# A windowed-attention plus MoE block on one core: q and k turned by VectorE block transposes and small SBUF-to-SBUF DMAs instead of by TensorE

### What is the reference?

```python
q = (x @ Wq.T).reshape(b, n, H, DH).transpose(0, 2, 1, 3)
kv = x @ Wkv.T
k = kv[..., :inner].reshape(b, n, H, DH).transpose(0, 2, 1, 3)
v = kv[..., inner:].reshape(b, n, H, DH).transpose(0, 2, 1, 3)
q = _l2norm(q) * q_scale
k = _l2norm(k) * k_scale
...
kw, vw = (look_around(kb), look_around(vb))          # own and previous block of 128
sim = jnp.einsum('bhnid,bhnjd->bhnij', qb * SCALE, kw)
sim = jnp.where(mask, sim, jnp.finfo(sim.dtype).min)
attn = jax.nn.softmax(sim, axis=-1)
o = jnp.einsum('bhnij,bhnjd->bhnid', attn, vw).reshape(b, H, n, DH)
o = o * gates[..., None]
return o.transpose(0, 2, 1, 3).reshape(b, n, inner) @ Wo.T
...
x = _layernorm(x + attention(x)); x = _layernorm(x + experts(x))
```

### What was edited?

The eight transposes of `turn_qk` and its PSUM use are gone. When VectorE has scaled both q and k of a group, it transposes every 32x32 block of the two inside the partitions (one instruction over 128x1024), and 16 DMAs of 32 KB per group, issued by SyncE, put the blocks in their place in a new SBUF tile. ScalarE then multiplies q by its scale in place (a new instruction) and copies the high parts from SBUF; VectorE takes the rest of q from SBUF, and the rest of k goes from VectorE to GpSimd. The tile `tq` exists once: a transpose waits until the other group's 16 DMAs have landed. The weights of the shared expert (`sh_raw`, 1 MB) are loaded behind the last attention step and no longer in step 2, as their place is taken. Some semaphores are merged.

```diff
 def turn_heads(s, g, first):                          # new, SyncE, for g = 0, 1 at the end of each step
+    sp.wait_ge(tq_s, 2 * s + g + 1)
+    settled(sp)
+    if not first:
+        sp.wait_ge(q_lo, 2 * s + g - 1)
+        settled(sp)
+        sp.wait_ge(k_lo, 2 * s + g - 1)
+        settled(sp)
...
+    for a in range(B):
+        for b in range(B):
+            sp.dma_start(qkT[b * R:(b + 1) * R, 1 - g, a, :, :, :].rearrange("p j h c -> p (j h c)"),
+                         tq[a * R:(a + 1) * R, b, :, :].rearrange("p j c -> p (j c)")).then_inc(qk_in[g], 16)
...
 def keys_low(u, g, upar):                             # new, GpSimd, both groups behind power(4 * s)
+    pool.wait_ge(qk_hi, 6 * u + 3 * g + 3)
+    settled(pool)
+    pool.tensor_tensor(by_block(kTl[:, upar, heads, :]), turned_heads(g, 1),
+                       by_block(kTh[:, upar, heads, :]).bitcast(F32), ALU.subtract).then_inc(k_lo, 1)
...
 def heads_T(u, g, par, middle):                       # ScalarE
-    act.wait_ge(tr_s, 4 * u + 2 * g + 1)
+    act.wait_ge(qk_in[g], 256 * (u + 1))
...
-    act.activation(qTh[:, g * HPG:(g + 1) * HPG, :], psT[0][:, :], ACT.Copy, scale=qks[:, 0:1])
+    q = qkT[:, 1 - g, :, 0, :, :].rearrange("p a h c -> p a (h c)")
+    act.activation(q, q, ACT.Copy, scale=qks[:, 0:1]).then_inc(qk_hi, 1)
+    act.wait_ge(qk_hi, 6 * u + 3 * g + 1)
+    act.activation(by_block(qTh[:, g * HPG:(g + 1) * HPG, :]), turned_heads(g, 0), ACT.Copy)
...
 def turn_qk(u, g, first):                             # TensorE, removed with its calls
-    for b in range(2):
-        pe.wait_ge(scaled, 4 * u + 2 * g + b + 1)
-        if g == 1:
-            pe.wait_ge(trev, 4 * u + b + 1)
...
-        for h in range(HPG):
-            mm = pe.transpose(psT[b][:, h * P:(h + 1) * P], qkn[:, 2 * g + b, h * P:(h + 1) * P],
-                              ident[:, :])
...
 def scale(s, j, attn_on):                             # VectorE
...
+    if j % 2:
+        dve.wait_ge(scaled, n + 1)
+        if attn_on or j >= 2:
+            settled(dve)
+            dve.wait_ge(qk_in[1 - j // 2], 256 * (s + j // 2))
+        dve.transpose(tq[:, :, :, :].rearrange("p b n c -> p n b c"),
+                      qkn[:, :, :].rearrange("p j (h b c) -> p (j h) b c", b=B, c=R)).then_inc(tq_s, 1)
...
 def heads_low(u, g, first):                           # VectorE
-    dve.scalar_tensor_tensor(out=qTl[...], in0=psT[0][:, :], scalar=qks[:, 0:1], in1=qTh[...], ...)
-    dve.tensor_tensor(kTl[...], psT[1][:, :], kTh[...], ALU.subtract)
+    dve.tensor_tensor(by_block(qTl[:, heads, :]), turned_heads(g, 0),
+                      by_block(qTh[:, heads, :]).bitcast(F32), ALU.subtract).then_inc(q_lo, 1)
...
 # SyncE, sh_raw
-    if not middle and s == 2:
-        sp.wait_ge(wog_s, 1)
-        sp.dma_start(sh_raw[:, :, :], w13T[E, :, :].rearrange("(c p) n -> p c n", p=P)).then_inc(sh_in, 16)
...
     in_steps(sp, step)
     sp.wait_ge(proj, 7 * NT)
     sp.wait_ge(x_lo, NT + 1)
     sp.wait_ge(ss_s, 4 * NT)
+    sp.dma_start(sh_raw[:, :, :], w13T[E, :, :].rearrange("(c p) n -> p c n", p=P)).then_inc(sh_in, 16)
```

More of the change, by code:

```diff
@@ L55 @@
 RS = 24
+B = 4
+R = P // B
 def block_kernel(nc, x, xT, wqkvT, woT, wo, wgT, bg, qs, ks, gateT, w13T, w2T, out):
@@ L121, in block_kernel @@
         sq = sbuf(sa, "sq", [P, GRP])
-        qkn = sbuf(sa, "qkn", [P, 4, GRP])
+        qkn = sbuf(sa, "qkn", [P, 2, GRP])
+        tq = sbuf(sa, "tq", [P, B, 2 * HPG, R])
         se = ExitStack()
@@ L144, in block_kernel @@
         so.close()
-        sh_raw = sbuf(sa, "sh_raw", [P, DC, GRP])
+        qkT = sbuf(sa, "qkT", [P, 2, B, 2, HPG, R])
         xr = sbuf(sa, "xr", [P, 2, DG])
@@ L185, in block_kernel @@
         s1.close()
+        s6 = ExitStack()
+        sbuf(s6, "to_the_last_high_part", [P, E - 1, DC, GRP])
+        sh_raw = sbuf(s6, "sh_raw", [P, DC, GRP])
+        s6.close()
         w13h = sbuf(sb, "w13h", [P, E, DC, GRP], F32R)
@@ L243, in block_kernel @@
         wg_split = sem("wg_split")
-        qks_s = sem("qks_s")
         xt_in = [sem(f"xt_in{i}") for i in range(2)]
@@ L257, in block_kernel @@
         v_s = sem("v_s")
-        tr_s = sem("tr_s")
+        tq_s = sem("tq_s")
+        qk_in = [sem(f"qk_in{g}") for g in range(2)]
         qk_hi = sem("qk_hi")
-        trev = sem("trev")
+        q_lo = sem("q_lo")
+        k_lo = sem("k_lo")
         sim_s = sem("sim_s")
@@ L274, in block_kernel @@
         res_s = sem("res_s")
-        bn_s = sem("bn_s")
-        mv_s = sem("mv_s")
+        stats_s = sem("stats_s")
         ve_s = sem("ve_s")
@@ L280, in block_kernel @@
         wo_n_in = sem("wo_n_in")
-        gate_sum = sem("gate_sum")
         gate_centred = sem("gate_centred")
@@ L296, in block_kernel @@
         b_const = sem("b_const")
-        blk_s = sem("blk_s")
-        experts_s = sem("experts_s")
+        placed = sem("placed")
         scat = sem("scat")
@@ L405, in taken, with by_block, turned_heads @@
             return (res_s2 if kind(q0) == "sh" else wres_s), row(q, q0) + 1
+        def by_block(heads):
+            return heads.rearrange("p h (a c) -> p h a c", c=R)
+        def turned_heads(g, k):
+            return qkT[:, 1 - g, :, k, :, :].rearrange("p a h c -> p h a c")
         def stored(q, q0):
@@ L508, in store_rows, with turn_heads @@
                 sp.dma_start(eo_d[bass.ds(w * P + T, P), :], zero_d).then_inc(zero_out, 16)
+            def turn_heads(s, g, first):
+                sp.wait_ge(tq_s, 2 * s + g + 1)
[5 more added lines that the diff above has]
+                    settled(sp)
+                elif g == 1:
+                    sp.wait_ge(wog_s, 2)
+                for a in range(B):
+                    for b in range(B):
+                        sp.dma_start(qkT[b * R:(b + 1) * R, 1 - g, a, :, :, :].rearrange("p j h c -> p (j h c)"),
+                                     tq[a * R:(a + 1) * R, b, :, :].rearrange("p j c -> p (j c)")).then_inc(qk_in[g], 16)
             def step(s, j, middle=False, group=None):
@@ L542, in step @@
                     sp.dma_start(zero_d.rearrange("p (h d) -> p h d", d=P), kTh[:, 1, 0:HPG, :].bitcast(F32)).then_inc(zero_in, 16)
-                if not middle and s == 2:
-                    sp.wait_ge(wog_s, 1)
-                    sp.dma_start(sh_raw[:, :, :], w13T[E, :, :].rearrange("(c p) n -> p c n", p=P)).then_inc(sh_in, 16)
+                if proj_on:
+                    for g in range(2):
+                        turn_heads(s, g, first=(not middle and s == 0))
             in_steps(sp, step)
@@ L615, in step @@
                 if q0 + 1 == S1:
-                    sp.wait_ge(experts_s, 1)
+                    sp.wait_ge(placed, 2)
                 if kind(q0 + 1) == "ex":
@@ L745, in normalise, with keys_low @@
                                    ALU.mult).then_inc(pn_s, 1)
+            def keys_low(u, g, upar):
+                heads = slice(g * HPG, (g + 1) * HPG)
+                pool.wait_ge(qk_hi, 6 * u + 3 * g + 3)
+                settled(pool)
+                pool.tensor_tensor(by_block(kTl[:, upar, heads, :]), turned_heads(g, 1),
+                                   by_block(kTh[:, upar, heads, :]).bitcast(F32), ALU.subtract).then_inc(k_lo, 1)
             def row_power(w):
@@ L754, in step @@
                 power(4 * s, first=(not middle and s == 0))
+                if attn_on:
+                    keys_low(s - 1, 0, 1 - par)
+                    keys_low(s - 1, 1, 1 - par)
                 if out_on:
@@ L783, in _ @@
             in_steps(pool, step)
+            keys_low(NT - 1, 0, (NT - 1) % 2)
+            keys_low(NT - 1, 1, (NT - 1) % 2)
             pool.wait_ge(f_hi, 1)
+            pool.wait_ge(q_lo, 2 * NT)
+            pool.wait_ge(k_lo, 2 * NT)
             pool.tensor_tensor(sh13l[:, :, :], sh_raw[:, :, :], sh13h[:, :, :].bitcast(F32), ALU.subtract).then_inc(sh_lo, 1)
@@ L798, in slot_table @@
             def slot_table():
-                pool.wait_ge(blk_s, 1)
+                pool.wait_ge(placed, 1)
                 pool.wait_ge(scat, 16 * NSC)
@@ L931, in heads_T @@
                     act.wait_ge(zero_in, 16)
-                act.activation(qTh[:, g * HPG:(g + 1) * HPG, :], psT[0][:, :], ACT.Copy, scale=qks[:, 0:1])\
+                if not middle and u == 0 and g == 0:
+                    act.wait_ge(gate_centred, 2)
+                q = qkT[:, 1 - g, :, 0, :, :].rearrange("p a h c -> p a (h c)")
+                act.activation(q, q, ACT.Copy, scale=qks[:, 0:1]).then_inc(qk_hi, 1)
+                act.wait_ge(qk_hi, 6 * u + 3 * g + 1)
+                act.activation(by_block(qTh[:, g * HPG:(g + 1) * HPG, :]), turned_heads(g, 0), ACT.Copy)\
                    .then_inc(qk_hi, 1)
-                act.wait_ge(tr_s, 4 * u + 2 * g + 2)
                 if not middle and u == 0 and g == 0:
                     act.wait_ge(w_lo, 2)
-                act.activation(kTh[:, par, g * HPG:(g + 1) * HPG, :], psT[1][:, :], ACT.Copy).then_inc(qk_hi, 1)
```

(86 more changed lines are left out.)

### What does the profiler show before the change?

The page is one execution under the profiler, slowest core; times in us unless marked ns, Lnnn a source line. Parts: engine busy times, 40 slices in busy tenths (PEclk is TensorE's granted clock), DMA queues, the critical chain, the costliest instruction groups (busy, mean ns, idle before and its releaser), DMA issues.

```text
span 1601.2 us, 31929 instructions
## 1 busy us (share of the span) xinstructions
PE 1564.6 (98%) x9650; PEld 1384.2 (86%) x9651; DVE 938.9 (59%) x2563; ACT 720.6 (45%) x1626; POOL 680.9 (43%) x637
## 2 busy tenths in 40 slices
PE   7899999999999999999999999999899999999997
PEld 6899999989999999989999999987678888888886
DVE  5555555655556555665566555668545555555376
ACT  4434333443334433443334333446455555555454
POOL 3323333243333533334324433253355555555376
PEclk9999999999999999999999999999999999999999
DMA  8122111110111111111112111139688888999995
GB/s 289 57 60 64 36 34 34 44 54 33 33 33 59 39 33 33 43 55 33 33 33 60 38 33 33 40 118 242 144 203 224 214 217 218 215 217 216 276 364 198
DMA packets 100960, 176.27 MB, mean 110 GB/s; under 512 B 11742, under 2 KB 28638, under 8 KB 100336
## 3 DMA queue, kind: packets, MB, share of 16 engines
q1 hardware_dynamic: 79360, 134.76, 25.3%
q0 software_dynamic: 20064, 40.86, 14.1%
q10 hardware_dynamic: 1488, 0.04, 0.1%
HBM read 128.04 MB, written 57.02 MB: 116 GB/s over the span
## 4 chain that ended last, share of the span: by engine, by line
PE 88%; DMA 5%; POOL 2%; DVE 2%; issue 2%; SPq 1%; ACT 1%; POOLq 0%; DVEq 0%; ACTq 0%
PE bank L1251 32%; PE bank L1174 14%; PE bank L1349 12%; PE bank L1326 7%; PE bank L1202 6%; PE bank L1300 6%; PE bank L1284 3%; PE bank L1313 3%; PE bank L1150 2%; DMA w_raw<-in_w2T 1%; PE bank L1185 1%; DMA passing<-in_wqkvT 1%; DMA slot_d<-rec_last,slot_last 1%; DMA slot_t<-slot_d,blk_u 1%; DMA bx<-x_d,idxc 1%
## 5 line engine op out<-in xcount | busy, mean ns | idle before, releaser
L1251 PE MATMUL bank<-wh,xh 128*128 128x512 f32 (+2 forms) x896 | 338.3, 378 | 2.4 <-DVE wl L1465 2.4
L1251 PE MATMUL bank<-wl,xh 128*128 128x512 f32 (+2 forms) x896 | 327.6, 366 | 0.0
L1251 PE MATMUL bank<-wh,xl 128*128 128x512 f32 (+2 forms) x896 | 327.1, 365 | 0.0
L737 POOL TENSOR_TENSOR rnorm<-ssmax,nhalf 128x4 f32<-128x4 f32 x128 | 131.8, 1030 | 389.3 <-DVE ssmax L1503 384.0
L1251 PEld LDWEIGHTS bank<-wh,xh 128*128 128x128 f32 x896 | 170.0, 190 | 29.1 <-DVE wl L1465 1.6
L1251 PEld LDWEIGHTS bank<-wh,xl 128*128 128x128 f32 x896 | 169.8, 189 | 28.5
L1251 PEld LDWEIGHTS bank<-wl,xh 128*128 128x128 f32 x896 | 170.0, 190 | 22.6
L923 ACT ACTIVATE sq<-bank 128x512 f32<-128x512 f32 x128 | 75.9, 593 | 169.2 <-PE bank L1251 166.2
L1511 DVE TENSOR_TENSOR qkn<-bank,rnorm 128x512 f32<-128x512 f32 x128 | 88.4, 690 | 107.6 <-POOL rnorm L737 107.6
L1498 DVE TENSOR_REDUCE ssum<-sq 128x4 f32<-128x512 f32 x128 | 87.7, 685 | 104.5 <-ACT sq L923 95.5
L1349 PE MATMUL bank<-woh,oh 128*128 128x256 f32 (+1 forms) x512 | 147.6, 288 | 1.0 <-DVE xr L1573 1.0
(11 more groups left out here) (225 smaller groups left out, 3866.6 us busy)
## 6 DMA issues: line engine op xcount, KB each, us to landing
w_raw<-in_w2T SPq DMA_DIRECT2D x71, 512.0 KB
eo_d<-zero_d SPq DMA_DIRECT2D x36, 256.0 KB, 3.0
xt<-in_xT SPq DMA_DIRECT2D x33, 256.0 KB, 3.1
xr<-in_x SPq DMA_DIRECT2D x32, 256.0 KB, 2.7
x_d<-xr SPq DMA_DIRECT2D x32, 256.0 KB, 2.1
eo_d<-xr SPq DMA_DIRECT2D x32, 256.0 KB, 2.3
w_f<-in_w13T SPq DMA_DIRECT2D x8, 1024.0 KB, 11.4
ga<-eo_d SPq DMA_DIRECT2D x16, 512.0 KB, 5.5
```

The costliest lines, as they stand in the source:

```text
L737: pool.tensor_tensor(rnorm[:, :], ssmax[:, :], nhalf[:, :], ALU.pow).then_inc(rn_s, 1)
L1251: mm = pe.matmul(b[:, 0:n], a[:, par, c, :], wt[:, c, cols], start=(c == 0 and k == 0), stop=(c == DC - 1 and k == 2))
```

### How fast was the old version?

| what | value |
| --- | --- |
| time, median of 3 runs | 1600.77 us (1597.90 to 1603.06) |
| span of the profiled execution | 1601.2 us |
| TensorE (PE) busy, whole span | 1564.6 us, 98% |
| TensorE's share of the chain that ended last | 88% |
| VectorE (DVE) / ScalarE (ACT) / GpSimd (POOL) busy | 59% / 45% / 43% |
| first and last transpose of `turn_qk` start at | 40.1 and 1062.6 us |
| a store of 256 KB from SBUF (x_d<-xr), issue to landing | 2.1 us |

### What was predicted before the run?

The prediction took TensorE, busy 468.75 of 470 us in the attention steps, to bound the kernel. Its sum was 1600.8 - 53 + 28 + 4, about 1580; it forecast 1578 us, between 1553 and 1618.

### What happened to the run time?

Slower: a run takes 7.5% more time than it did.

The kernel became slower: 1717.82 us (median) against 1599.34 us for the kernel before, run beside it; the ratio is 1.0745, 95% interval 1.073 to 1.0759. The profiled execution of the changed kernel took 1716.3 us.

A forecast was written before the change was run, and what follows sets the result against it.

The forecast's parts named there:

- the transfers have time: Attention steps: 16 issues at 0.41 us take 6.6, landed after about 9 us; the next transpose comes about 8 us later.
- The rival: 16 small transfers take some 13 us, not 9; VectorE stands still each step; about 1630 us; slower had 0.19.
- What the removed turns are worth: Attention steps: two turns of 0.83 us off TensorE in each of 32 steps save about 53 us.
- What VectorE's chain gives back: From k0 to v0: the added block transpose makes TensorE wait 0.7 to 1.1 us per step, some 28 us.
- The late load: Late loading of the shared expert's weights and the last tile's longer way cost another 4 us once.

### Why was the prediction wrong?

**Direction and size.** The prediction said 1578 us (its own sum comes to 1580), between 1553 and 1618, and faster; the kernel takes 1718 us, 7.45% slower. The main cause is the time that SyncE needs to issue 32 small transfers in each step. With 4 transfers of 128 KB in place of 16 of 32 KB per group, the same bytes and the same work on every other engine, the kernel took 1602 us, as before the change; with 16 transfers of 32 KB of another shape it took 1752 us. The number of issues is thus worth about 116 us (1717.8 - 1602.0), all that was lost. These two runs leave the blocks unturned and so work on other values; from the last scores to the end they take 529.9 and 534.4 us, the change 530.5 us, so the values do not show in the time there.

**The step that failed: "the transfers have time".** The prediction took 0.41 us for an issue from a single load, so 6.6 us for a group's 16 and about 9 us until they have landed, and counted nothing for waiting on them. In a run they follow each other at 0.63 us: the 16 take 10.0 us, and from the end of the block transpose (621.1 us) to the point where the second one may begin (632.75 us) it is 11.6 us, and the second transpose stood still for 2.4 us (4.2 us in the step before). Beside that mis-sized term, the prediction followed only the first of a step's two groups of heads. The second group's transpose has to wait for the first's landing, its 16 issues stand behind the first 16 on the one queue, and so it is through 10 us later still, plus a landing of 1.8 us or, in every second step, beside GpSimd's indirect stores, 5.1 to 8.2 us. In those steps TensorE has been waiting for it by then: in one of them it stands still for 3.77 us in front of the second group's scores, and is then granted the lower clock. How much of this the late landing adds by itself stays open: with the indirect stores moved to another place the kernel took 1751 us, as other transfers then landed late. SyncE's issues are 22% of the chain that ended last.

**The rival.** The prediction's strongest rival was near the mechanism: transfers of 13 us instead of 9, VectorE standing still for them inside the step, 1630 us. VectorE did stand still, and between 200 and 900 us TensorE waited 19.8 us for the work of VectorE behind it. But the largest wait, 37.6 us in the same stretch, lies where neither forecast nor rival looked, in front of the next step's scores of the second group, and the lower clock came on top. The loss was nearly four times as large (118 us against 30).

**What the removed turns are worth.** The prediction counted 53 us of TensorE's time. Two turns that hold TensorE for 0.79 us each stand in the trace, but that time isn't what the end gives back. With three quarters of the turns left out and nothing added, the kernel took 1579.2 us: 22.7 us came off, where the removed instructions held TensorE for 39. TensorE then waits for VectorE's rests of k at the second group's scores. A busy share of 99.7% in these steps hid that VectorE's chain runs close behind.

**What VectorE's chain gives back.** The prediction said 28 us, because the block transpose stands in VectorE's chain from the projection k0 to the projection v0, in front of the scaling (of q1) that v0 waits for. The mechanism was right, and for this term the size nearly so: with 4 transfers TensorE stands still 0.83 us in front of v0 in one step of the trace, and with both transposes cut from 1.25 to 0.31 us that wait is gone and the same kernel took 1570.9 us in place of 1602.0. That is 31 us, 1.0 us for each of 31 steps, about the 0.94 us cut off the first transpose; with 4 transfers no wait of TensorE hangs on the second. The forecast of 1.3 us for the transpose itself was good (1.25 us). What the prediction had at nothing is the rest of the 53 us, some 22: a TensorE with less to do also waits in front of k1 for the scaling of k0, and with the small transpose its weight loads still wait 0.83 us per step for scalings, those of k1 for the most part.

**The late load.** The prediction counted 4 us for the late weights of the shared expert and the last tile's longer way. The trace shows about 8: TensorE stands still for 6.7 us between the last tile's two groups of scores, for rows of tokens that SyncE loads behind the last small transfers and the late weights, and for 1.4 us for the shared expert's weights. With 4 transfers per group the first of these waits is not there and the second is 1.0 us, so most of it is again the price of the issues.

So the sum that the runs give, taken in this order, is: about 53 us off TensorE, 31 us back to the first block transpose, some 22 us to the other waits for VectorE, and 116 us to the issues.

The Trainium skill has a bearing on the small transfers. Its page "DMA: Bandwidth & Descriptors" advises, in the rules for kernel authors, to coalesce many small transfers, as those under 64 KB pay mostly overhead. The runs agree: an issue takes 0.60 us in a run of 128 KB transfers (2.40 us for 4) and 0.63 us in a run of 32 KB ones, and they land 2.1 and 1.8 us after it. The same rules say that an access pattern on SBUF which steps whole partitions in another than its leading dimension goes to wrong addresses, and that blocking is to be done with separate DMAs or on the DRAM side. That would be why the block permutation needs 16; no run here shows it.

### What carries over to other kernels?

Price a group of small transfers by the spacing of a run of them on their queue times their number, not by one issue or by the landing of one, and follow the last group of a step through to its reader, with every transfer ahead of it on that queue. Work taken off a full engine comes off the end only as far as the chains that feed it can run ahead: look for what ends its waits once it is faster, or leave the work out on the chip, as the run with three quarters of the turns left out did in one small edit. An instruction put between two links of such a chain costs its whole length there, even if its engine is busy for 59% of the time: 0.94 us cut off the transpose gave 1.0 us per step back. One put where no other engine waits behind it, as the second transpose with 4 transfers, costs nothing that shows.

### What did the runs show of the hardware?

- An issue on SyncE's queue takes 0.35 to 0.57 us where it is one of a few in a step, and 0.60 to 0.63 us in a run of small transfers, for 32 KB as for 128 KB, with 32 partitions as with 128. The 16 DMA engines are at a share of 0.23 in these steps, so they are not what sets the pace. What makes up the 0.6 us, and whether a second issuing queue would halve a group's 10 us, was not tried.
- Four indirect stores of 128 small records each, issued by GpSimd, go with later landings of other transfers: 5.1 to 8.2 us against 1.8 us for a 32 KB copy inside SBUF, and 5.9 us against 2.0 us from the issue of the zeros to the load that waits for the rows stored just before them. The cause of this was not looked into.
- A block transpose of 128x1024 float32 takes 1.25 us on VectorE, and one of 128x128 0.31 us.
